# Layer-norm row statistics made tile by tile in the cross attentions, the first four expert weight sets loaded in the router, and the shared expert's products put ahead of the expert selection

**Profile.** The page is one execution under the profiler, slowest core; times in us unless marked ns, Lnnn a source line. Parts: engine busy times, 40 slices in busy tenths (PEclk is TensorE's granted clock), DMA queues, the critical chain, the costliest instruction groups (busy, mean ns, idle before and its releaser), DMA issues. The chain is left out here.

```text
span 2005.9 us, 34524 instructions
## 1 busy us (share of the span) xinstructions
PE 1655.4 (83%) x10796; PEld 1262.5 (63%) x10797; DVE 1186.1 (59%) x3305; ACT 880.9 (44%) x2065; POOL 905.5 (45%) x918
## 2 busy tenths in 40 slices
PE   3899859799999999904419995799999989999985
PEld 2577625577777777602117774578888778888874
DVE  6566569533333333378677765667767767677652
ACT  1466522233333333301205552566666656666651
POOL 4233223477677777604011114564554445545530
PEclk8999979899999999957859997799999999999998
DMA  2233220266765547381010003000000220000001
GB/s 75 96 115 122 89 97 21 75 203 201 223 195 189 182 145 251 123 337 33 0 71 19 1 2 97 1 1 1 1 2 1 85 75 18 1 1 1 2 1 42
DMA packets 84958, 160.40 MB, mean 80 GB/s; under 512 B 19372, under 2 KB 61408, under 8 KB 81760
## 3 DMA queue, kind: packets, MB, share of 16 engines
q1 hardware_dynamic: 66016, 103.69, 15.8%
q0 software_dynamic: 18816, 55.07, 8.4%
HBM read 115.81 MB, written 42.81 MB: 79 GB/s over the span
## 5 line engine op out<-in xcount | busy, mean ns | idle before, releaser
L1562 PE MATMUL ex_psG<-ex_wgu,ex_xT 128*128 x672 | 243.9, 485 | 0.8 <-ACT ex_xT L1582 0.7
L1605 DVE TENSOR_TENSOR ex_hd<-ex_sg,ex_psG 128x176 f32<-128x176 f32 x168 | 56.8, 338 | 281.9 <-ACT ex_sg L1592 281.9
L1535 POOL DMA_INDIRECT moe_outs<-ex_yo,ex_idxs x168 | 165.9, 987 | 90.8 <-issue 53.5
L1529 POOL DMA_INDIRECT ex_xg<-moe_rows,ex_idxb x168 | 163.2, 971 | 51.8 <-issue 44.8
L1568 PE MATMUL ex_psD<-ex_wd,ex_hT 128*128 x672 | 172.6, 379 | 0.6 <-ACT ex_hT L1587 0.6
L2237 ACT ACTIVATE tf_pm<-tf_pm,tl_nb,tl_rqk 128x256 f32<-128x256 f32 x256 | 151.3, 596 | 15.6 <-DVE tl_nb L2391 15.3
L1568 PEld LDWEIGHTS ex_psD<-ex_wd,ex_hT 128*128 128x128 f32 x672 | 127.6, 190 | 44.8 <-issue 0.8
L1562 PEld LDWEIGHTS ex_psG<-ex_wgu,ex_xT 128*128 128x128 f32 x672 | 114.3, 190 | 64.8 <-issue 15.2
L805 ACT ACTIVATE ad_pT<-ad_psT 128x512 f32<-128x512 f32 x160 | 92.0, 596 | 128.0 <-PE ad_psT L728 128.0
L2005 POOL TENSOR_TENSOR tl_rl<-tl_mv,tf_eps 128x1 f32<-128x1 f32 x32 | 6.5, 203 | 286.4 <-DVE tl_mv L2495 286.4
L675 POOL TENSOR_TENSOR ad_xb<-keep_x_sb,at_gbo 128x256 f32<-128x256 f32 x32 | 23.3, 728 | 230.5 <-DVE keep_x_sb L849 230.5
(11 more groups left out here) (364 smaller groups left out, 4594.0 us busy)
## 6 DMA issues: line engine op xcount, KB each, us to landing
ex_wgu<-L_ffn_guT SPq DMA_DIRECT2D x64, 352.0 KB
co_a<-moe_outs SPq DMA_DIRECT2D x16, 1024.0 KB
ex_wd<-L_ffn_dT SPq DMA_DIRECT2D x64, 176.0 KB
ad_raw<-tf_split SPq DMA_DIRECT2D x16, 426.5 KB
tfw_hi<-ad_high SPq DMA_DIRECT2D x16, 426.5 KB, 2.5
tfw_lo<-ad_low SPq DMA_DIRECT2D x16, 426.5 KB, 2.9
ea_wqkv_hi<-tfw_hi SPq DMA_DIRECT2D x2, 1536.0 KB, 6.7
ea_wqkv_lo<-tfw_lo SPq DMA_DIRECT2D x2, 1536.0 KB, 9.3
```

Of the source, the lines that this page charges most:

```text
L1529: pool.indirect_dma_start(out=xg[:, t.s, :], out_offset=None, in_=dp.rows, in_offset=bass.IndirectOffsetOnAxis(ap=idxb[:, t.s:t.s + 1], ax ...
L1535: pool.indirect_dma_start(out=dp.outs, out_offset=bass.IndirectOffsetOnAxis(ap=idxs[:, u.s:u.s + 1], axis=0), in_=yo[:, u.s, :], in_offset ...
L1562: mm = pe.matmul(psG[:, a.par, 0:2 * EI], xT[:, a.par, k, :], wgu[:, bass.ds(expert_a % RING, 1), k, :], start=(k == 0), stop=(k == KC - 1))
```

**Timings so far.**

- time, median of 3 runs: 2008.06 us (2006.66 to 2008.15)
- the profiled execution's own time: 2007.71 us
- span of the profile: 2005.9 us
- busy: TensorE, weight load, VectorE, ScalarE, GpSimd: 1655.4, 1262.5, 1186.1, 880.9, 905.5 us
- mean granted TensorE clock: 0.929

**Task.**

```
x = x + tanh(g_xattn[0]) * cross_attention_0(layernorm(x), ctx)      # 16 heads of 16, 154 keys
x = x + tanh(g_ffn[0])   * mixture(layernorm(x))
x = x + tanh(g_xattn[1]) * cross_attention_1(layernorm(x), ctx)      # top fifth of the queries per head kept
x = x + tanh(g_ffn[1])   * transformer(layernorm(x))                 # 2 layers, 8 heads of 64, window 128

def mixture(x):                     # E = 64 experts, 8 per token, hidden size 176
    scores = sigmoid(x @ gate_w.T)
    # 4 of 8 groups of experts by the sum of their two best, then the 8 best experts in them
    rw = 2.5 * (chosen scores / their sum)
    routed = sum over e of rw[:, e] * (silu(x @ Wg[e].T) * (x @ Wu[e].T)) @ Wd[e].T
    shared = (silu(x @ Sg.T) * (x @ Su.T)) @ Sd.T     # hidden size 352
    return routed + shared
```

**Modification.**

- In both cross attentions VectorE makes `bn_stats` of a tile right behind the write of its new x, and `bn_aggr` one step later. The router and the transformer no longer make statistics; GpSimd starts with the reciprocal deviations, ahead of its memsets.
- The ring of expert weights (`wgu`, `wd`) is allocated around router and experts. The router's DMA queue loads experts 0 to 3 behind its last store, GpSimd clears `wd` there, and the router waits for the loads at its end. The experts stage starts its own loads with expert 4.
- In the router TensorE does the shared expert's `up` of block 1 and `down` of block 0 ahead of the counts instead of behind them.

```diff
@@ attend, VectorE, output() @@
                     dve.scalar_tensor_tensor(keep.x[:, tile, :], psT[:, b % 2, 0:D], keep.gates[:, layer:layer + 1],
                                              xb[:, b, :], ALU.mult, ALU.add).then_inc(s_x, 1)
+                    if n2 > 0:
+                        dve.wait_ge(s_stat, n2)
+                        last = (n2 - 1) // B + (n2 - 1) % B * TB
+                        dve.bn_aggr(keep.mv[:, last, :], keep.st[:, last, :])
+                    dve.wait_ge(s_x, n2 + 1)
+                    dve.bn_stats(keep.st[:, tile, :], keep.x[:, tile, :]).then_inc(s_stat, 1)
+                    if n2 == NT - 1:
+                        dve.wait_ge(s_stat, NT)
+                        dve.bn_aggr(keep.mv[:, tile, :], keep.st[:, tile, :])
@@ mixture @@
         dp = Dispatch(Core(nc, ctx, "dp"), nc)
+        dp.wgu = dp.c.sb("wgu", [P, RING, KC, 2 * EI])
+        dp.wd = dp.c.sb("wd", [P, RING, 2, D])
@@ router, DMA queue @@
             sp.wait_ge(s_place, 2)
             sp.dma_start(dp.rows[0:T, D + E:ROW].rearrange("(t p) c -> p t c", p=P), place[:]).then_inc(s_out, 16)
+            sp.wait_ge(s_wz, 1)
+            for s in range(RING):
+                sp.dma_start(dp.wgu[:, s], A[pre + "guT"][s].rearrange("(k p) n -> p k n", p=P)).then_inc(s_ring, 16)
+                sp.dma_start(dp.wd[0:EH, s], A[pre + "dT"][s].rearrange("(k p) n -> p k n", p=EH)).then_inc(s_ring, 16)
             sp.wait_ge(s_out, 16 * (3 + NB))
+            sp.wait_ge(s_ring, 32 * RING)
@@ router, GpSimd @@
+            for blk in range(NB):
+                row_rstd(pool, keep, range(blk * BT, (blk + 1) * BT), None, s_rs)
             pool.memset(zero[:, :, 0:D + E], 0.0).then_inc(s_z, 1)
             pool.iota(zero[:, :, D + E:ROW], pattern=[[P, STEPS], [0, E]], base=T * TOPK, channel_multiplier=1,
                       allow_small_or_imprecise_dtypes=True).then_inc(s_z, 1)
-            for blk in range(NB):
-                row_rstd(pool, keep, range(blk * BT, (blk + 1) * BT), s_mv, s_rs)
...
             pool.memset(dp.idx[:, GMAX:], 0).then_inc(s_c, 1)
+            pool.memset(dp.wd[:].rearrange("p r k n -> p (r k n)"), 0.0).then_inc(s_wz, 1)
@@ router, TensorE @@
             for f in range(len(SCH)):
                 up(0, f)
+            for f in range(len(SCH)):
+                up(1, f)
+            down(0)
 
             pe.wait_ge(s_c, 14)
             pe.wait_ge(s_sel, 1)
...
             mm.then_inc(s_cnt, 1)
-            for f in range(len(SCH)):
-                up(1, f)
-            down(0)
@@ router, VectorE @@
-            row_statistics(dve, keep, range(NT), s_st, s_mv)
@@ experts, DMA queue @@
             def arrived(i, s):
-                sp.wait_ge(s_w[s], 32 * (i + 1))
+                if not isinstance(i, int) or i > 0:
+                    sp.wait_ge(s_w[s], 32 * i)
                 sp.sem_inc(s_ready, 1)
...
-            sp.wait_ge(s_z, 2)
             for s in range(RING):
-                load(0, s)
-            with sp.Fori(1, E // RING) as i:
+                arrived(0, s)
+            for s in range(RING):
+                load(1, s)
+            with sp.Fori(2, E // RING) as i:
@@ experts, GpSimd @@
             pool.memset(hd[:].rearrange("p t k n -> p (t k n)"), 0.0).then_inc(s_z, 1)
-            pool.memset(wd[:].rearrange("p r k n -> p (r k n)"), 0.0).then_inc(s_z, 1)
@@ transformer, GpSimd @@
-                pool.wait_ge(s_aggr, 2 * w + 2)
...
+            rstd(0)
             for t in (hT1, hT1l):
                 pool.memset(t[:, :, 0, 0].bitcast(F32), 0.0).then_inc(s_z, 1)
             pool.memset(tf.zero[:], 0.0).then_inc(s_z, 1)
             pool.memset(tf.eps[:], EPS).then_inc(s_z, 1)
-            rstd(0)
@@ transformer, VectorE @@
-            statistics(0)
-            statistics(1)
             normalised(0)
-            for w in range(2, TB):
-                statistics(w)
```

More of the change, by code:

```diff
@@ L155, in row_rstd @@
     part = slice(tiles[0], tiles[-1] + 1)
-    pool.wait_ge(s_mv, tiles[-1] + 1)
+    if s_mv is not None:
+        pool.wait_ge(s_mv, tiles[-1] + 1)
     pool.tensor_scalar(keep.rstd[:, part], keep.mv[:, part, 1], EPS, None, ALU.add).then_inc(s_rs, 1)
@@ L630, in attend @@
         s_x = c.sem("x")
+        s_stat = c.sem("stat")
         block = ctx.enter_context(nc.Block())
@@ L904, in __init__ @@
     def __init__(self, c, nc):
+        self.c = c
         self.idx = c.sb("idx", [P, GMAX + STEPS], I32)
@@ L1023, in router @@
         s_place = c.sem("place")
+        s_ring = c.sem("ring")
+        s_wz = c.sem("wz")
         s_cnt = c.sem("cnt")
@@ L1457, in experts @@
         c = Core(nc, ctx, "ex")
-        wgu = c.sb("wgu", [P, RING, KC, 2 * EI])
-        wd = c.sb("wd", [P, RING, 2, D])
+        wgu, wd = dp.wgu, dp.wd
         idxb = c.sb("idxb", [P, STEPS], I32)
@@ L1498, in load @@
                 e = RING * i + s
-                if not isinstance(i, int) or e >= 2:
+                if s >= 2 and isinstance(i, int) and i == 1:
+                    arrived(1, s - 2)
+                elif not isinstance(i, int):
                     arrived(i + (s - 2) // RING, (s - 2) % RING)
-                if not isinstance(i, int):
-                    last = sp.value_load(dp.end[0:1, bass.ds(e - RING, 1)], min_val=1, max_val=GMAX)
-                    sp.wait_ge(s_d, last)
+                last = sp.value_load(dp.end[0:1, bass.ds(e - RING, 1)], min_val=1, max_val=GMAX)
+                sp.wait_ge(s_d, last)
                 sp.dma_start(wgu[:, s], A[pre + "guT"][e].rearrange("(k p) n -> p k n", p=P)).then_inc(s_w[s], 16)
                 sp.dma_start(wd[0:EH, s], A[pre + "dT"][e].rearrange("(k p) n -> p k n", p=EH)).then_inc(s_w[s], 16)
-            sp.wait_ge(s_z, 2)
             for s in range(RING):
-                load(0, s)
-            with sp.Fori(1, E // RING) as i:
+                arrived(0, s)
+            for s in range(RING):
+                load(1, s)
+            with sp.Fori(2, E // RING) as i:
                 for s in range(RING):
@@ L1853, in transformer @@
         s_const = c.sem("const")
-        s_stat = c.sem("stat")
-        s_aggr = c.sem("aggr")
         s_rstd = c.sem("rstd")
@@ L2318, in _ @@
         def _(dve):
[L2319 to L2324, removed]
             def normalised(w):
```

**Predicted.** Where the change acts, short serial starts were taken to bound the kernel. Router -2.6, experts -3, transformer -0.5 and cross attentions +1 made about -5 us: 2003.0 us, range 1997.5 to 2007.5.

**After the run.** The kernel now needs 0.53% less time.

The changed kernel takes 1995.42 us (median of 6 executions, 1993.95 to 1996.64) beside 2008.05 us of the kernel before. The medians differ by 12.6 us. The ratio of the two kernels' times is 0.9947, 95% interval 0.9932 to 0.9961, which would be 10.6 us less (7.8 to 13.7); in what follows "less" and "more" of a whole kernel go by such ratios with their intervals, unless medians are named. The profiled execution has a span of 1992.9 us, 13.0 less than before.

A forecast was written before the change was run, and what follows sets the result against it.

The forecast's parts named there:

- Router start: Router's start: statistics replaced by reciprocal deviations and a last bn_stats and bn_aggr; selection 5.1 us earlier, router net -2.6 us.
- Counts 0.5 us late: Router: TensorE does 17 us more work ahead of the counts, so they are ready 0.5 us late for VectorE.
- TensorE's restart, 2 us: Router: TensorE's idling moves ahead of the first tokens; restarting that loop at half clock costs 2 us.
- Experts' start: Start of the experts stage: -3 us, 1.5 from the index copy, the rest from free queues.
- Cross attentions +1 us: Cross attentions: about 0.5 us more VectorE work in each of 32 tiles; most fits into waits, +1 us taken.
- transformer -0.5 us net: Transformer's start: GpSimd's memsets pace what follows, so only about 0.5 us saved, net of the attention's tail.
- The strongest objection: Cross attentions: delayed exponentials reach TensorE, 0.35 us for 32 tiles, 11 us more, about 2013 us; chance of slower 0.08.

The follow-up runs named there:

- the repeated one: The changed kernel once more, no edit, beside new executions of the kernel before: ratio 0.9952 (0.9937 to 0.9968), medians 1996.77 us beside 2004.69.

**Why the prediction was wrong, and where it was right.**

Forecast were 2003.0 us, in a range of 1997.5 to 2007.5, from -5 us in the edited stretches. Measured were 1995.42 us. The main cause of the gain is what was forecast: waits at stage starts that nothing overlapped. By the traces of the changed kernel they give 7.9 us, which is 2000.1 us and inside the range. The rest, 4.7 us up to the 12.6 between the medians, was not found in an edited stretch. The time missed the range because the forecast put all other stages at no change, and the range was drawn round the sum of the edited ones.

**Router start: right, and undersized.** The statistics of 16 tiles stood alone ahead of everything; taking them away was forecast to bring the selection 5.1 us earlier. With the statistics alone moved into the attentions, the way from the last write of x to the first step of the selection fell from 31.4 to 25.5 us, so 5.9. The first normalisation accounts for 5.0. The other 0.9 came behind it: the gate's first products and the second block's transposes spent less time at half clock (in the changed kernel 3.42 us at a granted clock of 0.55 against 3.65 at 0.50, and 1.10 at 1.00 against 1.71 at 0.62).

**Counts 0.5 us late: the wrong mechanism.** The forecast had VectorE wait 0.5 us for the counts, as TensorE does more work ahead of them. They came in time. VectorE itself reached its first use of them 1.85 us later than the earlier selection would allow, because GpSimd's products and additions for the shared expert had moved beside it: the scan over the selection took 3.35 us instead of 2.28 while GpSimd added the shared expert's output, and a step on the group ranks 1.00 instead of 0.23 beside one of its products. The same work is gone from beside the following vector steps, which took 1.89 us less, so nothing was lost on balance. The Trainium skill (SBUF — State Buffer, "SBUF: two separate sides") says that a VectorE instruction with two SBUF inputs and a GpSimd instruction that reads SBUF exclude each other for a whole instruction. The trace agrees: the scan has two SBUF inputs, GpSimd's addition had begun 0.53 us ahead of it, and the scan was 1.07 us longer than without that addition.

**TensorE's restart, 2 us: right.** The forecast was that TensorE would take up the loop of tokens at half clock. With the shared products ahead of the counts it idled 16.1 us ahead of the first tokens, ran them at a granted clock of 0.50, and the step to the second took 5.9 us instead of 4.1. Taking only that order back shortened the router of the changed kernel by 2.2 us in its trace. By the traces this part of the change loses; in the times of whole executions 2 us cannot be told from chance here.

**Experts' start: right, and undersized.** 3 us were forecast, 1.5 of them from the copy of the indices and 1.5 from free DMA queues; 4.1 were measured, and 4.3 with the weight loads alone moved. The index copy fell from 1.73 to 0.17 us once no memset ran beside it. The gather's way from issue to use fell from 6.34 to 3.47 us, 2.87 less, once no weights were in flight. From its issue to its use the DMA engines' busy share was 0.96 before and 0.33 after.

**Cross attentions +1 us, transformer -0.5 us net: small, in the right places.** In the steady steps the added 0.5 us of vector work cost nothing: 10.87 us a tile before and after, as VectorE had waited 2.73 us for TensorE in each tile of the first attention and 2.52 in the second. Only the last tiles show it, 0.27 and 0.45 us. The strongest objection, that the delayed exponentials would reach TensorE and cost 0.35 us a tile, 11 us in all, did not come true. The transformer's start gained 0.4 us, taken back by the attention's end. Together the two terms were forecast at +0.5 us and measured at +0.3.

**The step that failed: unchanged stages were taken as fixed.** The forecast added up the edited stretches and put every other stage at nothing, without a reason. Between the two profiled executions those stages differ by 5.1 us. Behind idle times TensorE ran the same products at a granted clock of 0.50 or of 1.00: 32 products of the transformer's first tiles took 3.68 us before and 1.97 after, shortly behind 2.29 and 1.99 us of idling, which with their neighbours is 2.4 us; the second attention's last tile took 6.97 us and 5.85. That neither is the work of the edited code nearby is shown by the kernel in which only the weight loads were moved: it still had all statistics in the transformer's start, and these two stretches were as short as in the changed kernel. The kernel before with nothing but 3.7 us of delay behind the combine had both short as well. Its profiled execution was only 1.6 us longer than the one without the delay. And one kernel alone shows it: in two executions of the changed kernel eight products of the first attention, each time behind 2.20 us of idling, took 1.04 us at a granted clock of 1.00 and 1.84 at 0.50, and the tile 9.81 and 10.90 us.

Some of the 12.6 us may well be luck in the executions compared. The kernel before, left alone, took from 2000.84 to 2009.87 us in 29 of 31 executions on one chip, and its six executions in the first comparison all lay near the long end (2006.66 to 2009.11). On a second chip the medians were 2004.69 and 1996.77 us, 7.9 apart.

The Trainium skill (TensorE: Matmul & The Clock Gate, "What's actually happening") says that the clock gate's observation of TensorE runs freely, is not reset when a kernel starts, and that one kernel meets it differently from run to run. The traces agree in that the same products of the same changed kernel ran at either level in two executions (1.04 and 1.84 us); no run here shows what decides between them.

**What stays open.** The edited stretches sum to -6.15 us for the statistics, -4.1 for the ring and +2.25 for the shared products, -8.0 together. That is inside the interval of the first comparison (-13.7 to -7.8) and of the repeated one (-12.6 to -6.4), whose middles are -10.6 and -9.6. By the times of whole kernels the parts alone gave -7.8, -4.4 and -0.2 us, together -12.4, so nothing speaks for parts that gain more together than alone. Whether the 2 us between are chance, or the changed kernel meets the clock more kindly on average, these runs do not settle. One stretch of unchanged code hints at the second: from the experts' last tile to the first write of x in the second attention, the four profiled executions with the weight loads moved took 217.2 to 218.2 us, the four without 218.9 to 220.3 (3.7 us of delay taken off where it stood in there). Why is open.

**What to carry to other kernels.**

Look for work that a stage does alone at its start although its input was ready one tile at a time, and make it in the steady steps of the stage before, on an engine that waits there: here 16 statistics cost nothing in the steady loop, 0.3 to 0.5 us at its last tiles, and 5.0 us at the start (5.9 with the time at half clock that went with them). Filling an idle stretch of TensorE can open one further on; it pays only if the restart does not fall on the path, so look at what TensorE runs next and at how long it will have idled. A range for a kernel with many stages should be widened by what its unchanged stages can add or take, here about 5 us either way on 2000 (one kernel alone took 2000.84 to 2009.87 us), and a gain below that is read by stretches, not by the total.

**What the runs showed of the hardware that was not expected.**

- A VectorE copy of 128x8 integers took 0.17 us alone and 1.73 us beside a GpSimd memset of 1.80 us, in every kernel that had the two together. The Trainium skill (SBUF — State Buffer, "SBUF: two separate sides") lets a VectorE instruction in its two-port mode wait for a whole GpSimd instruction; that agrees with 1.73 us, though no run here shows the copy's mode.
- The profiled execution with 3.7 us of pure delay was only 1.6 us longer than the one without. Two later stretches were 3.5 us shorter in it, with TensorE at a granted clock of 1.00 where the other had 0.50. Over 12 executions the delay cost 3.8 us (1.4 to 6.2).
- In two executions of the same changed kernel the experts stage took 460.4 and 464.0 us. In the second one product waited 1.92 us for its weights, and the four products behind that wait took 2.01 us, where 1.45 is usual; the granted clock was 0.61 in the four us from there on, and 1.00 ahead of them.
